# Another order of a head's work and of the opening in the attention stage of a decoder layer

## The edit

In each head TensorE now computes the third score piece after six projection matmuls, and flips all three pieces together after three more; nine projection matmuls then come behind the product with V instead of ahead of it. The third flipped piece goes to the bank of the second score piece, with two new waits. VectorE does the bias of all three pieces and the negated maximum before any low half; ScalarE moves the weight splits behind the exponentials; GpSimd makes one bias tile before V's third part. The opening has no zero matmuls and no pieces of weights: Q, K and V come whole and are projected one after the other by the general code, Q's low half is VectorE's, and x comes through SyncE's queue. Of the second batch's x six chunks are split in step 0 and two in step 1.

```diff
-    SPLITS = {0: ((8, 9), (), (), (10, 11)), 2: ((), (12,), (13,), ()), 3: ((), (14,), (15,), ())}
-    FIRST_CHUNKS = ((0, 1), (1, 2), (2, 4), (4, 8))
+    SPLITS = {0: ((), (), (8, 9), (10, 11, 12, 13)), 1: ((), (), (), (14, 15))}
...
+    flip[2] = score[1]
...
     def sync(sp):
-        for k, (first, end) in enumerate(FIRST_CHUNKS):
-            for kind in (Q, K):
-                sp.dma_start(w_raw[:, kind, first:end, :].rearrange("p c n -> p (c n)"),
-                             dram["wqkv"][kind, :, first * P:end * P]).then_inc(w_first_in[k], 16)
+        load_w(0, Q)
+        for n in range(XR):
+            load_x(n)
+        load_w(0, K)
+        load_w(0, V)
         for n in range(XR, C):
             load_x(n)
-        load_w(0, V)
...
     def gpsimd(pool):
+            if has(s, -1):
+                make_bias((s - 1) * HG + 1, 1)
             if has(s, -1):
                 pool.wait_ge(v_second_done, s)
                 nc.gpsimd.tensor_tensor(v[:, 1 - par, :, :, 2, :], v_rest[:, :, :, :],
                                         v[:, 1 - par, :, :, 1, :], ALU.subtract).then_inc(v_done, 1)
             if has(s, -1):
-                for j in range(1, HG):
+                for j in range(2, HG):
                     make_bias((s - 1) * HG + j, j % 2)
...
     def scalar(act):
-        for n in range(XR):
-            act.dma_start(x_raw[:, n, :], dram["x_t"][0, n, :, :]).then_inc(x_in[n], 16)
         act.wait_ge(zero_done, 1)
         nc.scalar.activation(zero[:, :], zero[:, :], ACT.Exp, bias=0.0, scale=0.0)
-        for k, (first, end) in enumerate(FIRST_CHUNKS):
-            for n in range(first, end):
-                split_x(n)
-                if n == first:
-                    act.wait_ge(w_first_in[k], 32)
-                    for kind in (Q, K):
-                        nc.scalar.activation(w_half[HI][:, kind, first:end, :], w_raw[:, kind, first:end, :],
-                                             ACT.Copy).then_inc(w_first_hi, 1)
+        split_w(0, Q)
+        for n in range(XR):
+            split_x(n)
+        split_w(0, K)
+        for n in range(XR, C):
+            split_x(n)
         split_w(0, V)
...
+                if has(s, -1):
+                    exponentials()
                 if j == 2 and works(s, 1):
                     split_w(s + 1, Q)
                 if j == 3 and works(s, 1):
                     split_w(s + 1, K)
-                if has(s, -1):
-                    h = (s - 1) * HG + j
-                    act.wait_ge(top_done, h + 1)
...
     def vector(dve):
-        nc.vector.memset(att_t[:, :], 0.0).then_inc(warm_done, 1)
+        dve.wait_ge(w_hi_done, 1)
+        nc.vector.tensor_tensor(w_half[LO][:, Q, :, :], w_raw[:, Q, :, :],
+                                w_half[HI][:, Q, :, :].bitcast(fp32), ALU.subtract).then_inc(w_done, 1)
         for n in range(C):
             split_x(n)
...
                 if scores:
                     bias_scores(h, j, 0)
                     bias_scores(h, j, 1)
+                    bias_scores(h, j, 2)
+                    dve.wait_ge(biased, h * 3 + 3)
+                    nc.vector.tensor_scalar(neg_top[:, j % 2, :], top[:, j % 2, :], -scale, None,
+                                            ALU.mult).then_inc(top_done, 1)
+                if j == 1 and has(s, 0):
+                    qk_lo(s, par, Q)
                 if flips:
                     pt_lo(h - 1, j, 0)
-                if j == 1 and has(s, 0):
-                    qk_lo(s, par, Q)
                 if flips:
                     pt_lo(h - 1, j, 1)
...
-                if scores:
-                    bias_scores(h, j, 2)
...
     def tensor(pe):
-        def project_first():
...
         def score_piece(h, j, unit_par, k):
             wait(pe, biased, h * 3 + (1 if k == 2 else 0))
+            if k == 1:
+                wait(pe, pt_done, (h - 1) * 3)
...
         def flip_piece(h, j, k):
             if k == 0:
                 pe.wait_ge(exp_done, h + 1)
-            wait(pe, pt_done, h * 3 + (1 if k == 2 else 0))
+            wait(pe, pt_done, h * 3)
...
                     score_piece(h, j, 1 - par, 1)
                 if not (isinstance(s, int) and s == 1 and j == 0):
                     project_next(6)
+                if scores:
+                    score_piece(h, j, 1 - par, 2)
+                if not (isinstance(s, int) and s == 1 and j == 0):
+                    project_next(3)
...
                 if flips:
-                    flip_piece(h - 1, (j - 1) % 2, 0)
-                    flip_piece(h - 1, (j - 1) % 2, 1)
-                if not (isinstance(s, int) and s == 1 and j == 0):
-                    project_next(3)
+                    flip_piece(h - 1, j, 0)
+                    flip_piece(h - 1, j, 1)
+                    if scores:
+                        pe.wait_ge(biased, h * 3 + 2)
+                    flip_piece(h - 1, j, 2)
...
-                if scores:
-                    score_piece(h, j, 1 - par, 2)
-                if not (isinstance(s, int) and s == 1 and j == 0):
-                    project_next(3)
-                if flips:
-                    flip_piece(h - 1, (j - 1) % 2, 2)
-                project_next(6)
...
                     last.then_inc(o_done, 1)
-        pe.wait_ge(warm_done, 1)
-        for n in range(WARM):
-            nc.tensor.matmul(misc[:, :], att_t[:, 0:P], att_t[:, :], start=True, stop=True)
+                if not (isinstance(s, int) and s == 1 and j == 0):
+                    project_next(3)
+                project_next(6)
```

More of the change, by code:

```diff
@@ L37 @@
 EARLY = 6
-WARM = 3
 MB = F // P
@@ L137, in attention @@
     w_in = [sem(f"w_in{k}") for k in range(3)]
[L138 to L141, removed]
     w_hi_done = sem("w_hi_done")
@@ L234, in load_w @@
             sp.dma_start(w_raw[:, kind, :, :].rearrange("p c n -> p (c n)"), source).then_inc(w_in[kind], 16)
-        for k, (first, end) in enumerate(FIRST_CHUNKS):
-            for kind in (Q, K):
-                sp.dma_start(w_raw[:, kind, first:end, :].rearrange("p c n -> p (c n)"),
-                             dram["wqkv"][kind, :, first * P:end * P]).then_inc(w_first_in[k], 16)
+        load_w(0, Q)
[3 more added lines that the diff above has]
+        load_w(0, V)
         for n in range(XR, C):
             load_x(n)
-        load_w(0, V)
+        sp.dma_start(consts[:, :], dram["consts"]).then_inc(consts_in, 16)
         sp.dma_start(qkv_bias[:, :], dram["qkv_bias"]).then_inc(consts_in, 16)
-        sp.dma_start(consts[:, :], dram["consts"]).then_inc(consts_in, 16)
         load_w(1, Q)
-        load_x(C)
-        load_x(C + 1)
+        for n in range(C, C + XR):
+            load_x(n)
         load_w(1, K)
-        load_x(C + 2)
-        load_x(C + 3)
         def step(s, par, batch):
@@ L260, in step @@
                     load_x(B * C + (s - (UNITS - 2)) * C // 2 + n)
-            if isinstance(s, int) and s == 1:
-                for n in range(C + XR, B * C):
-                    load_x(n)
             if works(s, 1):
                 load_w(s + 1, V)
+            if isinstance(s, int) and s == 0:
+                load_x(C + XR)
+                load_x(C + XR + 1)
             if has(s, 0):
@@ L275, in step @@
                                      qk[rows, a:b + 1:b - a, :].bitcast(fp32)).then_inc(stacked[j], 16)
+            if isinstance(s, int) and s == 0:
+                for n in range(C + XR + 2, B * C):
+                    load_x(n)
             if works(s, 2):
@@ L294, in split_w @@
         def split_w(u, kind):
-            pool.wait_ge(w_hi_done, u * 3 + kind - 1)
+            pool.wait_ge(w_hi_done, u * 3 + kind + 1)
             nc.gpsimd.tensor_tensor(w_half[LO][:, kind, :, :], w_raw[:, kind, :, :],
@@ L351, in split_w @@
         def split_w(u, kind):
-            act.wait_ge(w_in[kind], u * 16 + (16 if kind == V else 0))
+            act.wait_ge(w_in[kind], u * 16 + 16)
             wait(act, proj_done, (u - 1) * 3 + kind + 1)
@@ L395, in step @@
                     settled(act)
-                    source = o_ps if isinstance(s, int) and s == 1 else proj[1 - par]
-                    nc.scalar.activation(v_t[:, :], source[:, :], ACT.Identity,
+                    nc.scalar.activation(v_t[:, :], proj[1 - par][:, :], ACT.Identity,
                                          bias=bias_of(s - 1, V)).then_inc(v_t_done, 1)
@@ L409, in step, with exponentials @@
                     nc.scalar.activation(att_t[:, :], misc[:, :], ACT.Copy, scale=1.0 / PROB_UP).then_inc(att_t_done, 1)
+                def exponentials():
+                    top_of = (s - 1) * HG + j
+                    act.wait_ge(top_done, top_of + 1)
+                    if j == 0:
+                        wait(act, inv_done, (s - 2) * 2)
+                    for i in (3, 2, 0, 1):
+                        cols = probs[:, j % 2, BLOCK_AT[i]:BLOCK_AT[i] + P * (i + 1)]
+                        last = nc.scalar.activation(cols, cols, ACT.Exp, bias=neg_top[:, j % 2, i:i + 1],
```

(25 more changed lines are left out.)

## The program it belongs to

```python
qkv = jnp.einsum('bsd,od->bso', x, w_qkv) + b_qkv
scores = jnp.einsum('bqhd,bkhd->bhqk', q, k) * scale
scores = scores + alibi[None, :, None, :]
scores = jnp.where(causal[None, None, :, :], scores, jnp.float32(-1000000000.0))
attn = jax.nn.softmax(scores, axis=-1)
out = jnp.einsum('bhqk,bkhd->bqhd', attn, v).reshape(B, S, D)
```

## Baseline

| | before |
|---|---|
| time, median of 3 (lowest to highest) | 1528.78 us (1528.12 to 1528.98) |
| the profiled execution: its own time, its span | 1530.62 us, 1528.8 us |
| TensorE matmul busy | 1511.6 us (99%) |
| TensorE idle in each 10 us from 60, 70, 80, 90 and 100 us | 0.98, 1.11, 0.00, 0.97, 1.16 us |
| TensorE idle in each 10 us from 110 to 470 us | 0.00 us |
| granted clock of TensorE, every slice from 0 to 600 us | 1.00 |
| six projection matmuls on the chain of waits, near 120 us | 1.37 to 1.46 us |

### Profiler output for the unedited kernel

The page is one execution under the profiler, slowest core; times in us unless marked ns, Lnnn a source line. Parts: engine busy times, 40 slices in busy tenths (PEclk is TensorE's granted clock), DMA queues, the critical chain, the costliest instruction groups (busy, mean ns, idle before and its releaser), DMA issues.

```text
span 1528.8 us, 24323 instructions
## 1 busy us (share of the span) xinstructions
PE 1511.6 (99%) x8342; PEld 1103.6 (72%) x8342; DVE 669.1 (44%) x1435; ACT 665.4 (44%) x1373; POOL 354.7 (23%) x257
## 2 busy tenths in 40 slices
PE   8999999999999999999999999999999999999998
PEld 6778888888888888888888885544468844444786
DVE  4777777777774638722133564321210042121012
ACT  5677777777885333223235432311123322111332
POOL 6445455455672333444100000000000000000000
PEclk9999999999999999999999999999999999999999
DMA  8456455464673422232232321222212214222122
GB/s 260 138 132 172 112 149 162 113 162 136 163 204 125 165 83 96 83 124 96 83 97 85 88 90 56 83 79 72 82 56 75 90 56 150 70 82 83 49 75 96
DMA packets 68375, 167.12 MB, mean 109 GB/s; under 512 B 10064, under 2 KB 10832, under 8 KB 68304
## 3 DMA queue, kind: packets, MB, share of 16 engines
q1 hardware_dynamic: 67728, 165.13, 35.9%
q10 hardware_dynamic: 576, 1.05, 0.2%
HBM read 124.19 MB, written 8.39 MB: 87 GB/s over the span
## 4 chain that ended last, share of the span: by engine, by line
PE 92%; ACT 2%; DVE 2%; issue 2%; DMA 1%; POOL 0%; SPq 0%; DVEq 0%; POOLq 0%; ACTq 0%
PE bank L1722 25%; PE bank L646 16%; PE bank L1133 14%; PE bank L1766 12%; PE bank L1433 11%; PE bank L667 4%; PE bank L734 3%; PE bank L657 2%; ACT probs L448 1%; PE bank L1778 1%; DMA x_raw<-in_x_t 1%; PE bank L1451 0%; PE bank L699 0%; DVE pt_lo L534 0%; PE bank L712 0%
## 5 line engine op out<-in xcount | busy, mean ns | idle before, releaser
L1722 PE MATMUL bank<-x2t_hi,gu 128*128 128x512 f16 x896 | 339.6, 379 | 0.0
L1722 PE MATMUL bank<-x2t_lo,gu 128*128 128x512 f16 x896 | 339.6, 379 | 0.0
L646 PE MATMUL bank<-t_hi,w_hi 128*128 128x512 f32 x408 | 174.9, 429 | 1.2 <-POOL w_lo L296 1.2
L1722 PEld LDWEIGHTS bank<-x2t_hi,gu 128*128 128x128 f16 x896 | 87.7, 98 | 105.5 <-issue 0.5
L1722 PEld LDWEIGHTS bank<-x2t_lo,gu 128*128 128x128 f16 x896 | 87.7, 98 | 105.1
L1766 PE MATMUL bank<-wd,h_hi 128*128 128x512 f32 x416 | 162.2, 390 | 0.0
L1766 PE MATMUL bank<-wd,h_lo 128*128 128x512 f32 x416 | 161.9, 389 | 0.0
L296 POOL TENSOR_TENSOR w_lo<-w_raw,w_hi 128x1024 fp32r<-128x1024 f32 x52 | 124.5, 2395 | 158.3 <-ACT w_hi L355 158.3
L646 PE MATMUL bank<-t_lo,w_hi 128*128 128x512 f32 x408 | 161.0, 395 | 0.0
L646 PE MATMUL bank<-t_hi,w_lo 128*128 128x512 f32 x408 | 160.3, 393 | 0.0
L448 ACT ACTIVATE probs<-probs,neg_top 128x512 f32<-128x512 f32 (+3 forms) x256 | 141.1, 554 | 12.3 <-DVE neg_top L591 12.2
(11 more groups left out here) (157 smaller groups left out, 2578.5 us busy)
## 6 DMA issues: line engine op xcount, KB each, us to landing
stack<-qk SPq DMA_DIRECT2D x256, 128.0 KB, 2.4
gu<-in_gate_up SPq DMA_DIRECT2D x56, 512.0 KB, 3.5
w_raw<-in_wqkv SPq DMA_DIRECT2D x46, 512.0 KB, 5.3
dw_raw<-in_dense SPq DMA_DIRECT2D x42, 512.0 KB, 3.5
ctx_raw<-in_ctx SPq DMA_DIRECT2D x64, 256.0 KB, 2.6
wd_raw<-in_down SPq DMA_DIRECT2D x56, 256.0 KB, 2.6
att_t_scratch<-att_t SPq DMA_DIRECT2D x16, 256.0 KB, 5.5
resid<-in_x SPq DMA_DIRECT2D x2, 2048.0 KB, 10.8
```

What stands on the lines that cost most here:

```text
L646: last = nc.tensor.matmul(proj[(par + kind) % 2][:, :], w_half[a][:, kind, c, :], x_half[b][:, batch, c, :], start=(n % (3 * C) == 0), sto ...
L1722: last = nc.tensor.matmul(bank[:, :], gu[:, p, g, c, :], x2t_half[half][:, b, c, :], start=(c == 0 and half == HI), stop=(c == C - 1 and h ...
```

## Timing with the edit

Change in run time: +0.21%.

The changed kernel takes 1531.97 us (median of 15 runs, 1530.76 to 1534.72), the kernel before 1528.98 us (15 runs, 1527.77 to 1530.73) in the same comparison. The ratio is 1.0021, 95% interval 1.0015 to 1.0028: slower by some 3 us, where a faster kernel, at 1525.5 us, had been forecast. The profiled execution of the changed kernel took 1532.21 us with a span of 1530.4 us; that of before happened to be 1.6 us above its median, so the two spans differ by 1.6 us only.

The account below looks back on a forecast made before the run. TensorE was taken to bound attention, leaving 7.6 us of idle time between 20 and 480 us to win. Sum: 1528.8 - 3.5 - 2.3 + 2.3 - 0.3 = 1525.0 us, forecast 1525.5 with collisions, range 1521.0 to 1531.0.

Parts of the forecast that it names:

- a new order frees 0 to 1 us there: Attention stage, TensorE's slices full from 110 us: reordering the same matmuls gains only where engines change over, 0 to 1 us.
- Moving six of the eight x splits into the first group and scoring all pieces before the flips: Attention, 60 to 110 us: returns about 3.5 us of the 4.2 us that TensorE idles there.
- all collisions of x splits: Attention: allowance for x splits still colliding, 0.5 us, raising the sum of 1525.0 us to the forecast 1525.5 us.
- The first product starts at 7.9 us and the first 72 products end 2.3 us later: Opening: VectorE first subtracts Q's whole weights, about 1.4 us; Q then stalls for the fifth x chunk; 2.3 us lost.
- The waits for w_lo: First unit: these and the stack's waits, 2.3 us together, go because Q and K end before V.
- The slower side: Opening at half clock without warming matmuls, about 5.6 us, half hidden, plus shared-bank waits: about 1533 us; slower had chance 0.21.

## Afterwards

### Why the prediction was wrong

The main cause of the measured outcome: in step 1, the first step that attends, two subtractions of x (the low halves of chunks 14 and 15 of the second batch) stand in VectorE's stream ahead of the bias and maxima of that step's last head. TensorE, which in the new order needs those maxima right after six projections, waited 6.1 us for them and ran at half the rate for some 4 us afterwards, which cost 1.8 us more. With only these two subtractions moved behind that head's scoring, the kernel took 1523.48 us: 8.5 us less than the changed kernel's 1531.97, and 5.4 us less than the kernel before. The wait fell to 0.8 us and step 1 from 36.87 to 28.30 us; of these 8.6 us some 7.1 us are the wait and the lower rate behind it, and some 1.2 us another stretch at the lower rate, near 35 us, ahead of the place where the two kernels differ.

Point by point:

- *TensorE sets the pace in the steady steps, and a new order frees 0 to 1 us there* (0.3 us in the sum). The bound was of the right size, and low: 27.73 us per step became 27.55, some 2 us over the attention. It was found in every kernel with the new order but one, also with the order changed alone.
- *Moving six of the eight x splits into the first group and scoring all pieces before the flips returns about 3.5 us.* This is the step that failed. Of the six, four stood in the first group already. Of the four splits in the busy steps 2 and 3, two went there and two to step 1. Steps 2 and 3, freed of them, returned 6.0 us, more than forecast, but step 1 became 6.3 us longer than before. For all collisions of x splits the prediction allowed 0.5 us, and the only time that it gave for a split on VectorE was the 0.69 us of the opening. In place, VectorE first stood idle 2.9 us with the split at the head of its queue, since ScalarE had the exponentials and a weight split to finish ahead of its own part; then the two subtractions took 3.86 us, each ending 0.55 us behind a GpSimd instruction; and the bias came only then.
- *The trace of the kernel before showed this price already.* At each of the four splits in steps 2 and 3 VectorE stood idle 2.57 us for ScalarE's half, as in the line below, and two of the four subtractions (from 62.90 and 93.71 us) took 1.56 and 1.55 us instead of 0.69. In the old order no wait of TensorE's for those maxima lasted more than 1.0 us.

```profile
102.32 0.69 DVE L503 TENSOR_TENSOR t_lo<-x_raw,t_hi 128x512 fp32r<-128x512 f32 x1 [2.57 <-ACT t_hi L359]
```

- *The parts of the change were added up as if they did not meet.* The loss depends on both halves. With the new opening and split places under the old order of a head, the same two splits made TensorE wait 2.0 us, and the kernel took 1528.99 us, ratio 1.0002 (0.9993 to 1.0011). With the new order alone it took 1529.54 us, ratio 1.0007 (0.9998 to 1.0016). Together they gave 1.0021.
- *The first product starts at 7.9 us and the first 72 products end 2.3 us later, because the fifth x chunk is asked for late.* Right in substance: 7.37 us, and V was ready 2.5 us later. The chunk was asked for at 7.25 us and landed 4.21 us after. In the profiled executions of other kernels with this opening V was ready between 27.16 and 29.75 us, so this term varies by over 2 us.
- *The waits for w_lo (GpSimd's low half of a weight) and for the stack (a load of Q and K) go, which cancels that.* They went, but a wait of 1.85 us for the first maxima of step 1 came in their place, because VectorE was still splitting four x chunks of the second batch beside GpSimd (7.58 us for four, from 24.13 us).
- *The slower side was pictured, at 1533 us, as the lost warming matmuls and the bank that a score piece and a flipped piece now share.* The direction was seen, the mechanism was not. With the three matmuls on zeros put back the kernel took 1532.01 us, as without them: the fifth x chunk holds the thirteenth product until 13 us at either rate. With the shared bank left as it is, the kernel with the two subtractions moved was the fastest of all.
- *Nothing was foreseen near 450 us.* ScalarE splits weights behind the exponentials in the new order, so GpSimd starts on Q's low half at 445.31 us instead of 441.46 and reaches its last chunks of the dense stage's input late: TensorE waits 1.7 us. The wait is there in the kernels with that order and gone when the weight splits stand first. But with those first the steady steps took 0.8 us more each, and the kernel 1536.79 us in all.

The measured 1531.97 us lie 1 us above the range of 1521.0 to 1531.0 us; its upper end left no room for a single wait of this size.

### What to carry to other kernels

An instruction that nobody needs for hundreds of microseconds can still stand in front of one that is needed now: on an engine that takes its stream in order, put such work behind the urgent result, not ahead of it, and look at what the engine that feeds it has still to do. Price work that is moved by the place that it goes to, beside what runs there on the engines that share its path, not by its stand-alone time. When a change has two halves that move the same waits, run each half alone and both together before the halves are added up.

### What the runs showed of the hardware

A VectorE instruction of four columns can be held as long as a large one: the negated maximum (128 x 4, SBUF to SBUF) took 0.17 us at 57.98 us in the changed kernel. In the kernel with the two subtractions behind the scoring it took 2.28 us, where it began 0.13 us behind GpSimd's w_lo of 2.39 us, and it ended with it (54.61 and 54.59 us). The Trainium skill, page "SBUF — State Buffer", section "Who interferes with whom", lists `tensor_scalar`, which this is, among the instructions that can contend with GpSimd; here it did.

After the 6.1 us without a matmul, which end at 56.74 us, products of the changed kernel started 0.43 us apart, and from 61.8 us 0.23 us apart again; the granted clock had a mean of 0.71 from 50 to 60 us. Behind a wait of 1.85 us the rate fell in the changed kernel (0.83 from 30 to 40 us) and did not in the one with the subtractions moved (1.00); what made the difference was not settled. The Trainium skill, page "TensorE: Matmul & The Clock Gate", section "Part 1: The HAM clock gate (the "warmup" mystery)", tells of a clock that halves when TensorE has been idle and comes back under load, which agrees with the rows of the long wait. In the changed kernel's opening the products are 0.43 us apart too, from 7.93 to 12.20 us, while the windows give a granted clock of 1.00 there: the spacing of equal matmuls is the safer reading.
